# Six tiles of key rows turned on TensorE, latent sums in any of three PSUM banks, new orders on all engines

## The diff under test

Tiles 4 and 5 are now turned on TensorE as well (TURNED is 6) instead of being loaded a second time, turned. The latent sum of a unit takes the bank that the table names, one of three, where it was always ps_pv. All lists of calls of SyncE, TensorE, ScalarE and VectorE and the bank table are new; the set of calls is otherwise the same.

```diff
+TURNED = 6
 BANK_USES = [
-    [("w", 1), ("w", 2), ("qt", 1), ("q", 4), ...
+    [("x", 0), ("x", 5), ("qt", 0), ("w", 4), ("q", 4), ("w", 5), ("pv", 3), ("w", 6), ("q", 6), ("pv", 6), ...
...
         def load_wo(q):
             if q == 0:
                 sp.wait_ge(k_stats, NT)
+                sp.wait_ge(x_turned, TURNED)
...
-            sp.dma_start(x_t[:, i, :], x_cols[i - NT // 2]).then_inc(x_t_in[i], 16)
+            sp.dma_start(x_t[:, i, :], x_cols[i - TURNED]).then_inc(x_t_in[i], 16)
...
-        load_own(); load_key_weights(); load_x(0); load_x(1); load_own_tables(); load_query_weights(); load_x(2); load_x(3)
-        load_pack(0); load_x_t(4); load_key_rope(0); load_x_t(5); load_x_t(6); load_own_mask(); load_pack(1); load_pack(2)
-        load_x(4); load_x_t(7); load_x(5); load_x(6); load_pack(3); load_x(7); ...
+        load_key_weights(); load_own(); load_x(0); load_x(1); load_x(2); load_own_tables(); load_x(3); load_query_weights()
+        load_x(4); load_x(5); load_pack(0); load_key_rope(0); load_pack(1); load_x_t(6); load_pack(2); load_x(6); load_x(7)
+        load_x_t(7); load_pack(3); load_pack(4); ...
...
         def weighted_latents(u):
-            free_bank(pe, "pv", u)
+            dst = free_bank(pe, "pv", u)[:, 0:KL]
...
         def key_product(i):
-            if i < NT // 2:
+            if i < TURNED:
                 pe.wait_ge(x_t_ready, i + 1)
...
-        warm_up(2, 4); own_transposes(); key_weight_transposes(); row_transposes(0); row_transposes(1); own_products()
-        row_transposes(2); row_transposes(3); key_product(0); key_product(1); key_product(2); key_product(3)
-        query_latent_transposes(); query_weights(0); key_product(4); key_product(5); query_weights(1); queries(0)
-        key_transposes(0); query_weights(2); queries(1); query_transposes(0); queries(2); query_transposes(1)
-        key_product(6); query_weights(3); key_product(7); scores(0); ...
+        warm_up(2, 4); key_weight_transposes(); row_transposes(0); row_transposes(1); own_transposes(); key_product(0)
+        row_transposes(2); row_transposes(3); key_product(1); key_product(2); own_products(); row_transposes(4)
+        row_transposes(5); key_product(3); query_weights(0); key_product(4); query_latent_transposes(); key_product(5)
+        query_weights(1); queries(0); key_product(6); query_weights(2); queries(1); query_transposes(0); queries(2)
+        query_transposes(1); key_transposes(0); key_product(7); query_weights(3); scores(0); ...
...
-        own_statistics(); key_weight_statistics(); own_rows_normalised(); key_weights_centred(); query_latents()
-        key_statistics(0); key_statistics(1); key_statistics(2); query_row_scales(); key_sums(0); key_statistics(3)
-        key_variances(0); key_norms(0); query_latent_rests(); query_weight_rests(0); key_reciprocals(0); key_latents(0)
-        key_rope_scaled(0); query_weight_rests(1); query_rows(0); key_statistics(4); query_weight_rests(2); query_rows(1)
-        key_rests(0); key_statistics(5); query_column_rests(0); key_statistics(6); query_column_rests(1); key_statistics(7)
-        key_variances(1); query_weight_rests(3); key_sums(1); masked_scores(0); ...
+        key_weight_statistics(); own_statistics(); key_weights_centred(); own_rows_normalised(); key_statistics(0)
+        key_statistics(1); key_statistics(2); key_statistics(3); query_latents(); key_variances(0); key_statistics(4)
+        key_statistics(5); key_sums(0); key_norms(0); query_weight_rests(0); key_reciprocals(0); query_latent_rests()
+        query_weight_rests(1); query_row_scales(); key_latents(0); query_rows(0); key_rope_scaled(0); query_weight_rests(2)
+        query_rows(1); key_statistics(6); query_column_rests(0); key_statistics(7); query_column_rests(1); key_rests(0)
+        key_sums(1); key_variances(1); key_norms(1); masked_scores(0); ...
```

More of the change, by code:

```diff
@@ L88 @@
 BANK_USES = [
-    [("w", 1), ("w", 2), ("qt", 1), ("q", 4), ("w", 5), ("q", 5), ("turn", 0), ("turn", 2), ("w", 7), ("q", 7),
-     ("qt", 7), ("o", 0), ("o", 2), ("o", 4), ("o", 6), ("o", 8), ("o", 10), ("o", 12), ("o", 14), ("z", 0),
-     ("turn", 11), ("turn", 12), ("turn", 13), ("turn", 14)],
[9 rows of a table removed]
-     ("turn", 15)],
[9 rows of a table added]
+    [],
+    [("pv", 0), ("pv", 2), ("pv", 5), ("pv", 7), ("turn", 3), ("pv", 9), ("pv", 10), ("pv", 12), ("pv", 13),
+     ("turn", 5), ("pv", 14), ("turn", 6), ("pv", 15), ("turn", 7), ("pv", 16), ("pv", 18), ("pv", 19), ("pv", 23),
+     ("pv", 25), ("turn", 9), ("pv", 27), ("pv", 28), ("turn", 10), ("turn", 11), ("pv", 29), ("turn", 13), ("turn", 14)],
 ]
@@ L436, in stored @@
             sp.wait_ge(out_done, 32)
-        load_own(); load_key_weights(); load_x(0); load_x(1); load_own_tables(); load_query_weights(); load_x(2); load_x(3)
-        load_pack(0); load_x_t(4); load_key_rope(0); load_x_t(5); load_x_t(6); load_own_mask(); load_pack(1); load_pack(2)
-        load_x(4); load_x_t(7); load_x(5); load_x(6); load_pack(3); load_x(7); load_pack(4); load_key_rope(1); load_pack(5)
-        load_pack(6); load_pack(7); load_wo(1); load_gate_tables(); load_gate_zeros(); load_gate_weights(); load_gate_mask()
-        load_gate_rows(); load_wo(0); load_wo(2); load_wo(3); load_wo(4); load_wo(5); load_wo(6); load_wo(7); store(0)
+        load_key_weights(); load_own(); load_x(0); load_x(1); load_x(2); load_own_tables(); load_x(3); load_query_weights()
+        load_x(4); load_x(5); load_pack(0); load_key_rope(0); load_pack(1); load_x_t(6); load_pack(2); load_x(6); load_x(7)
+        load_x_t(7); load_pack(3); load_pack(4); load_own_mask(); load_key_rope(1); load_pack(5); load_pack(6)
+        load_gate_rows(); load_pack(7); load_gate_tables(); load_wo(0); load_gate_zeros(); load_gate_weights()
+        load_gate_mask(); load_wo(1); load_wo(2); load_wo(3); load_wo(4); load_wo(5); load_wo(6); load_wo(7); store(0)
         store(1); stored()
@@ L575, in weighted_latents @@
                     blk = slice(b * P, (b + 1) * P)
-                    pe.matmul(ps_pv[:, 0:KL], hi[:, blk], v_parts[:, b, 0:KL], start=b == 0, stop=False)
-                    pe.matmul(ps_pv[:, 0:KL], hi[:, blk], v_parts[:, b, KL:2 * KL], start=False, stop=False)
+                    pe.matmul(dst, hi[:, blk], v_parts[:, b, 0:KL], start=b == 0, stop=False)
+                    pe.matmul(dst, hi[:, blk], v_parts[:, b, KL:2 * KL], start=False, stop=False)
                 pe.wait_ge(pt_done, k + 1)
                 for b in blocks:
-                    mm = pe.matmul(ps_pv[:, 0:KL], lo[:, b * P:(b + 1) * P], v_parts[:, b, 0:KL], start=False, stop=b == g)
+                    mm = pe.matmul(dst, lo[:, b * P:(b + 1) * P], v_parts[:, b, 0:KL], start=False, stop=b == g)
             mm.then_inc(pv_ready, 1)
         def key_product(i):
-            if i < NT // 2:
+            if i < TURNED:
                 pe.wait_ge(x_t_ready, i + 1)
@@ L656, in _ @@
[L656 to L680, removed]
@@ new lines, in _ @@
+        query_weights(1); queries(0); key_product(6); query_weights(2); queries(1); query_transposes(0); queries(2)
+        query_transposes(1); key_transposes(0); key_product(7); query_weights(3); scores(0); query_weights(4)
+        query_transposes(2); scores(1); queries(3); scores(2); queries(4); query_transposes(3); scores(3)
+        prob_transposes(0); prob_transposes(1); query_weights(5); scores(4); weighted_latents(0); prob_transposes(2)
+        prob_transposes(3); scores(5); weighted_latents(1); key_transposes(1); scores(6); prob_transposes(4)
@@ new lines, in _ @@
+        weighted_latents(2); queries(5); prob_transposes(5); weighted_latents(3); scores(7); scores(8); weighted_latents(4)
+        weighted_latents(5); query_weights(6); prob_transposes(6); prob_transposes(7); query_transposes(4); scores(9)
+        queries(6); scores(10); prob_transposes(8); weighted_latents(6); weighted_latents(7); attended_transpose(0)
+        scores(11); attended_transpose(1); prob_transposes(9); weighted_latents(8); scores(12); attended_transpose(2)
+        attended_transpose(3); prob_transposes(10); query_weights(7); weighted_latents(9); query_transposes(5); scores(13)
@@ new lines, in _ @@
+        prob_transposes(11); queries(7); scores(14); prob_transposes(12); query_transposes(6); weighted_latents(10)
+        scores(15); query_transposes(7); scores(16); prob_transposes(13); weighted_latents(11); weighted_latents(12)
+        scores(17); prob_transposes(14); weighted_latents(13); scores(18); scores(19); attended_transpose(4)
+        attended_transpose(5); prob_transposes(15); output_weights(0); weighted_latents(14); scores(20); prob_transposes(16)
+        scores(21); attended_transpose(6); output_weights(1); prob_transposes(17); weighted_latents(15); scores(22)
@@ new lines, in _ @@
+        scores(23); prob_transposes(18); output_weights(2); attended_transpose(7); scores(24); scores(25)
```

(125 more changed lines are left out.)

21 lines of the change are left out of this document (removed), and 18 rows, old and new, of the table BANK_USES.

## The program it belongs to

```python
xn = layernorm(x)
q = rms_norm(xn @ wq_a.T, q_norm_w) @ wq_b.T          # 192 latents, 32 heads of 128 + 64 rope
kv = xn @ wkv_a.T                                      # 64 latents + 64 rope
kv_up = rms_norm(kv_c, kv_norm_w) @ wkv_b.T            # k_nope and v of each head
scores = (q_nope . k_nope + rope(q_pe) . rope(k_pe)) * scale
s = softmax(causal(scores)) @ v, all heads, @ wo.T
g = silu(xn @ W_deq.T + bias)    # W_deq = (W_q - zeros) * scales * scale2 * mask
return x + s * g
```

## The kernel as it stood

| what | us |
|---|---|
| median of 3 runs | 143.01 (142.59 to 143.02) |
| the profiled execution, its own time | 144.08 |
| its span, slowest core | 142.3 |
| spans of the eight cores | 139.2 to 142.3 |

### One profiled run, no edit

The page is one execution under the profiler, slowest core; times in us unless marked ns, Lnnn a source line. Parts: engine busy times, 40 slices in busy tenths (PEclk is TensorE's granted clock), DMA queues, the critical chain, the costliest instruction groups (busy, mean ns, idle before and its releaser), DMA issues.

```text
span 142.3 us, 3466 instructions; the slowest of 8 cores (139.2 to 142.3 us)
## 1 busy us (share of the span) xinstructions
PE 131.6 (92%) x1256; PEld 101.0 (71%) x1256; DVE 101.7 (71%) x272; ACT 99.9 (70%) x256; POOL 43.4 (31%) x59
## 2 busy tenths in 40 slices
PE   5937998889899989999999999999999999999980
PEld 2526997668688877989999666559585756588870
DVE  0700739999998898879997888977569576944043
ACT  4123645577889979999886998888969977664500
POOL 4000076419977150604033067000703603030000
PEclk9997899999999999999999999999999999999999
DMA  3899999991299999992000046767580620000002
GB/s 135 171 337 314 325 287 339 309 325 78 25 366 253 300 322 373 324 394 93 0 2 7 0 163 210 290 207 275 199 319 5 244 90 5 0 0 5 0 0 76
DMA packets 6065, 25.49 MB, mean 179 GB/s; under 512 B 672, under 2 KB 1440, under 8 KB 4512
## 3 DMA queue, kind: packets, MB, share of 16 engines
q1 hardware_dynamic: 6048, 25.27, 53.6%
HBM read 25.00 MB, written 0.26 MB: 178 GB/s over the span
## 4 chain that ended last, share of the span: by engine, by line
PE 74%; DVE 12%; DMA 6%; issue 3%; ACT 2%; SPq 1%; ACTq 0%; DVEq 0%
PE ps_t L560 12%; DMA sm_long<-wqa_t 6%; PE ps_gap L500 6%; PE ps_y L500 5%; PE ps_long L449 4%; PE ps_long L451 4%; PE ps_long L450 4%; PE ps_pv L576 4%; PE ps_pv L580 3%; PE ps_pv L577 3%; PE ps_long L592 3%; PE ps_y L449 3%; PE ps_gap L507 2%; PE ps_short L449 2%; PE ps_y L451 2%
## 5 line engine op out<-in xcount | busy, mean ns | idle before, releaser
L924 DVE TENSOR_TENSOR pt_lo_long<-ps_t,pt_hi_long 128x512 f16<-128x512 f32 (+3 forms) x32 | 17.3, 584 | 2.2 <-ACT pt_hi_long L759 2.2
L909 DVE CUSTOM_DVE_ANT_0 sm_long<-ps_long,causal 128x1024 f32<-128x1024 f32 (+3 forms) x16 | 16.3, 1019 | 1.1 <-PE ps_long L451 0.9
L748 ACT ACTIVATE p_long<-sm_long,row_min 128x1024 f32<-128x1024 f32 (+3 forms) x16 | 16.0, 1000 | 0.9 <-DVE row_min L909 0.9
L759 ACT CAST pt_hi_long<-ps_t 128x512 f16<-128x512 f32 (+3 forms) x32 | 14.7, 515 | 2.6 <-PE ps_t L560 2.3
L560 PE MATMUL ps_t<-ident,p_long 128*128 128x128 f32 x104 | 14.2, 275 | 0.0
L1111 POOL TENSOR_TENSOR b_lo<-pack,b_hi 128x256 fp32r<-128x256 f32 x8 | 5.8, 731 | 26.8 <-ACT b_hi L724 26.5
L768 ACT ACTIVATE o_row<-ps_pv,row_rcp 128x64 f32<-128x64 f32 x32 | 10.4, 324 | 4.8 <-PE ps_pv L580 4.5
L449 PE MATMUL ps_long<-k_hi,q_hi 128*128 128x512 f32 (+2 forms) x32 | 12.3, 384 | 0.0
L560 PEld LDWEIGHTS ps_t<-ident,p_long 128*128 128x128 f32 x104 | 11.7, 140 | 0.7
L1132 POOL TENSOR_TENSOR x_t<-x_t,gate_zero 128x512 f32<-128x512 f32 x4 | 5.1, 1287 | 21.3 <-ACT x_t L774 21.3
L451 PE MATMUL ps_long<-k_hi,q_lo 128*128 128x512 f32 (+2 forms) x32 | 11.3, 352 | 0.0
(11 more groups left out here) (290 smaller groups left out, 381.1 us busy)
## 6 DMA issues: line engine op xcount, KB each, us to landing
wo_raw<-wo_t SPq DMA_DIRECT2D x8, 1152.0 KB, 6.0
pack<-q_pack SPq DMA_DIRECT2D x8, 768.0 KB, 8.5
wo_raw<-x SPq DMA_DIRECT2D x8, 256.0 KB, 9.4
x_t<-x_cols SPq DMA_DIRECT2D x4, 256.0 KB, 11.1
gate_scale<-w_scale SPq DMA_DIRECT2D x1, 1024.0 KB, 15.0
gate_zero<-w_zero SPq DMA_DIRECT2D x1, 1024.0 KB, 16.7
x_t<-w_int SPq DMA_DIRECT2D x1, 1024.0 KB, 18.8
x_t<-w_mask SPq DMA_DIRECT2D x1, 1024.0 KB, 22.5
```

Of the source, the lines that this page charges most:

```text
L748: act.activation(probs[:, 0:width], masked[:, 0:width], ACT.Exp, scale=-1.0, bias=row_min[:, u:u + 1], accum_out=row_sum[:, u:u + 1]).then ...
L759: act.copy(hi[:, c * BANK:c * BANK + width], ps_t[k % 2][:, 0:width]).then_inc(pt_hi, 1)
L909: dve.tensor_tensor_reduce(masked[:, 0:width], ps[:, start:start + width], causal[:, S - width:S], -SCALE, -MASKED, ALU.add, ALU.min, row_ ...
L924: dve.tensor_tensor(lo[:, cols], ps_t[k % 2][:, 0:width], hi[:, cols], ALU.subtract).then_inc(pt_done, 1)
```

## On the chip

Run time went down by 1.1%.

| what | before | after |
|---|---|---|
| median of 6 runs, us | 143.01 | 141.79 |
| ratio to before (95% interval) | | 0.9894 (0.9845 to 0.9942) |
| profiled execution, its own time, us | 144.08 | 142.15 |
| its span, slowest core, us | 142.3 | 140.4 |
| TensorE's last matmul ends, median of the eight cores, us | 135.8 | 134.6 |

One run of the six after, 156.11 us, had one die at a granted clock of 0.82 to 0.88 and is left out of the ratio. The kernel is 1.06% faster (0.6 to 1.6% by the interval), about 1.5 us.

The account below looks back on a forecast made before the run. TensorE was taken to carry the chain from first scores at 36.60 us to the end. Early products 1.0 us and statistics 1.8 us gave 2.8; two thirds, 1.8, off 143.0 gave 141.2 us, range 139.4 to 143.3.

Parts of the forecast that it names:

- the own-row product starts 1.6 us later: Early TensorE work: its weights land behind two more row tiles, 512 KB at some 320 GB/s, so it starts at 13.3 us.
- two thirds of that reach the end: From first scores to kernel end: of 2.8 us, 1.8 us counted, as TensorE was already near nine tenths busy there.
- First scores 2.8 us sooner: TensorE's first scores, taken at 36.60 us before: 1.0 us from the early products and 1.8 us from VectorE's statistics.
- The row at 36.60 us: Point in the profile before, taken as TensorE's first scores; what the change can win lies ahead of it.
- First half of the keys 1.0 us sooner: Early key products on TensorE: three of four stand ahead of the own-row product, ending at 18.4 us instead of 19.4.
- Statistics out of VectorE's chain, 1.8 us: VectorE before the first scores: statistics of tiles 3, 4 and 5, 0.6 us each, move into time when VectorE waited.
- Packs land about as before, as the bytes ahead of the third are nearly the same: Weight-pack loads before the first scores: landing times about unchanged, because nearly the same bytes stand ahead of the third.
- The added turns cost 1.7 us, all inside the early sum: Turning tiles 4 and 5 on TensorE: 0.85 us each at the low clock, already counted in the 18.4 us.
- Three banks take away waits of some tenths: Latent sums: free choice of bank removes waits of some tenths of a us at most.
- TensorE never idle from 60 us on, and the later orders neutral: From 60 us to the end: TensorE never stands idle, and the later orders of calls were taken as neutral.

## Afterwards

### Why the forecast of 141.2 us came near, and which of its steps failed

The main cause of the 1.06% is that two things fit together. Tiles 4 and 5, turned on TensorE, need no second load of 512 KB, and the new orders, which the three banks allow, can use the time. Each was measured. In the new orders, four turned tiles with their loads take 0.9996 of the time before, the change with six 0.9894, and a kernel with neither turns nor loads 0.9889: the bytes are worth 1.1%, about 1.5 us, and the turns show no cost. In the old orders leaving out the same loads gives 0.9990, nothing within its interval of 0.3%. New lists ahead of the first scores with old ones behind give 0.9979, and the reverse 0.9981.

The metric is the slowest core, and the recorded span and mean granted clock of every core say more than the ratios. In some executions a core's granted clock falls once to half early on, as core 6 of the profiled execution before had 0.57 from 12 to 16 us. In the profiled executions of the kernels below, the ten cores with a mean clock of 0.988 or less all had such a fall between 11 and 30 us, and no other core had one before its last matmul. So a mean of 0.988 or less is counted as a fall here.

| kernel, executions that the ratios count | span of the slowest core, us | span of the median core, us | cores with the fall |
|---|---|---|---|
| before, 42 | 141.35 | 139.60 | 50 of 336 |
| the changed kernel, 5 | 139.90 | 138.65 | 0 of 40 |
| new lists ahead of the first scores only, 10 | 141.15 | 139.93 | 2 of 80 |
| new lists behind them only, 8 | 141.15 | 139.45 | 12 of 64 |
| new orders, four turned tiles with loads, 12 | 141.35 | 140.12 | 12 of 96 |
| new orders, neither turns nor loads, 6 | 139.65 | 138.85 | 1 of 48 |
| old orders without the loads, 12 | 141.50 | 139.80 | 21 of 96 |

So of the 1.45 us by which the slowest core became faster, the median core has 0.95, and the rest is that the slowest core now stands less far behind it. In 32 of the 42 executions of the kernel before, the slowest core was one with the fall; in the changed kernel no core had it. The falls are frequent with the old start or with the extra loads, and rare where the new start goes without them. What in these starts sets them off was not tested.

**The reasoning had the right direction and a near size, 1.8 us against some 1.5 measured, but not by its own steps, so the near size is luck.** It said: the own-row product starts 1.6 us later but the first half of the keys is ready 1.0 us sooner; the statistics of three tiles, 1.8 us, leave VectorE's chain; so the first scores come 2.8 us sooner, and two thirds of that reach the end.

- **First scores 2.8 us sooner: failed.** They start at 30.8 us after and 30.9 before, in the median of the cores. Two readings led there. The row at 36.60 us, taken for the first scores, is the second unit's; on the same core the first started at 34.0. And that core was not typical: it ran its start at a granted clock of 0.86 between 8 and 20 us, where core 3 had 1.00, and copied its first half of the keys at 19.4 us, when the median core did so at 16.3.
- **First half of the keys 1.0 us sooner: failed.** It is 2.5 us later, 18.8 against 16.3 us. The later landing of the own-row weights was rightly seen (10.3 to 13.1 us, where 1.6 us were forecast), but against a start that on seven cores had not been late. The sum also priced the own-row product at 2.47 us, as core 6 ran it in part at half clock; at the full clock of the changed kernel it is 1.30 us. The kernel before, core 3, and then after (first the eight matmuls of the own-row product, from the start of the first to the start of the last; then ScalarE's copies of the two key halves):

```profile
L643 PE MATMUL ps_pv<-sm_long,own_t x8: 326/326/401, 10.2 to 11.4; 128*128 128x192 f32 x8
L817 ACT COPY p_long<-ps_long x2: 369/372/374, 16.3 to 31.5; 128x256 f32<-128x256 f32 x2
```

```profile
L647 PE MATMUL ps_pv<-sm_long,own_t x8: 326/326/328, 12.7 to 13.9; 128*128 128x192 f32 x8
L822 ACT COPY p_long<-ps_long x2: 374/377/380, 18.4 to 29.1; 128x256 f32<-128x256 f32 x2
```

  The second numbers of the ScalarE rows are where the change does win: the second half of the keys comes 1.6 us sooner in the median, and as the new list of VectorE takes its latents at 34.1 us and not at 38.2, the long units start 1.1 us sooner.
- **Statistics out of VectorE's chain, 1.8 us: right as a term, spent elsewhere.** They moved from 17.4, 24.6 and 28.1 us to 10.7, 15.4 and 16.0 us. That the time went to the first half of the keys, which is later and now stands in the same stretch, is argued from the order of VectorE's work and not shown by a run of its own.
- **Packs land about as before, as the bytes ahead of the third are nearly the same: right for the third, wrong as a dismissal.** In the median of the cores the third pack lands at 22.6 us (22.8 before), and the second at 19.0 (20.5 before), as 320 KB of other loads now stand behind it. That the bytes ahead of the third stay the same is what the turning pays for. With the two loads put back in the new orders, the second pack lands at 20.7 us and the third at 24.3; with neither loads nor turns they land at 19.2 and 22.8, and the 1.5 us are there again. The traces before and after have 301 to 327 GB/s on each core from 8 to 20 us with the DMA engines full, so 512 KB cost about 1.6 us of everything queued behind them. The Trainium skill's page "DMA: Bandwidth & Descriptors", section "Where 436 GB/s comes from", says that a load from HBM is bound by the HBM share of a core, about 358 GB/s. The rates of this stretch lie below that figure, while single slices of 3.56 us before reach 394 GB/s, above it.
- **The added turns cost 1.7 us, all inside the early sum: mis-sized.** They are 0.9 us of TensorE work at full clock (eight transposes of 0.109 us; the forecast's 0.85 us for a tile came from a stretch at half clock), and of that none shows in the time.
- **Three banks take away waits of some tenths: true of the old orders, and beside the point.** The wait on the one bank was 0.4 us before. In the new orders one bank costs 9.4 us of waits and 7.7% of the time. The Trainium skill's page "PSUM — Partial Sum Buffer", section "PSUM bank collisions raise a hardware error", says that a TensorE write and another engine's read of one bank in the same partitions must be kept apart even where they touch different columns. No run here lets the two meet: the waits measured are those that the program asks for, and as the sums all take the same 64 columns it would need them in any case.
- **TensorE never idle from 60 us on, and the later orders neutral: failed.** The busy row of 20.00 us hides gaps, as the records of matmuls overlap. By the spacing of the matmuls TensorE is idle for 2.9 us between 46 and 120 us, and was for 3.7. With the new lists only behind the first scores those 0.8 us are won too, but 0.7 us are lost between 31 and 46 us, where they want the second half of the keys sooner than the old start gives it.

The two halves of the change are worth more together than apart. The ratios (1.06% against 0.2% and 0.2%) leave it open, as their intervals are half a per cent wide. The median core does not: with only the early half it is 0.3 us slower than before, with only the late half 0.15 us faster, and with both 0.95 us faster, where the standard error of each of these spans is 0.1 us or less. What stays open is which single call of the new lists makes them want the early keys.

### What to carry to other kernels

A load that looks free because its data is needed late is paid for by every load queued behind it while the DMA engines are full. To tell whether bytes, work or orders are the cause, leave out each alone, the bytes with and without the new orders: a resource that is worth nothing in the old order can be worth the whole gain in the new one. Take milestones from the median core and not from the slowest, which may be the one whose start was disturbed. And where the metric is the slowest core, compare the median core too: the two tell a gain in every core from one in the spread between the cores.

### What the runs showed of the hardware

A 128 x 128 float32 transpose starts every 0.109 us and a float32r product of 512 columns every 0.232 us when TensorE is full, while their records last 0.27 and 0.39 us: the busy share of 92% before and 93% after hides that TensorE was idle for 15.2 and 13.1 us of the time to its last matmul, by this count. A disturbed start is not made good: core 6 before, with a granted clock of 0.91 over the first 20 us, started its first scores 3.1 us behind the median core and ended its last matmul 2.5 us behind it. Over 42 executions of the kernel before, 50 of 336 cores had a mean clock of 0.988 or less, the mark of such a start; in the four kernels with the new start and without the extra loads it was 3 of 216.
